# Attention: the row maximum over eight slots as one reduce, with the node matrix made ahead of it

### What does this kernel compute?

```python
def _L0_gnn_ref(feat, efeat, W_msg, b_msg, W_attn, b_attn, src, dst):
    w_m = (efeat @ W_msg + b_msg).reshape(E, in_f, -1)
    w_a = (efeat @ W_attn + b_attn).reshape(E, in_f, -1)
    h_src = feat[src][:, :, None]
    e1 = w_m * h_src
    e2 = w_a * h_src
    seg_max = jax.ops.segment_max(e2, dst, num_segments=N)
    ex = jnp.exp(e2 - seg_max[dst])
    denom = jax.ops.segment_sum(ex, dst, num_segments=N)
    attn = ex / denom[dst]
    ft = jax.ops.segment_sum(e1 * attn, dst, num_segments=N)
    return ft.sum(axis=1)
```

### What was edited?

The three two-input maxima (8 slots to 4, to 2, to 1) with their buffer `higher` and their semaphore are replaced by one `tensor_reduce` that reads `pair` with the slot axis innermost. The comparison that makes `same` stands before it in place of between the first and the second maximum. The new order drops the wait for the block before's `row_peaked`, which guarded `higher`.

```diff
-        higher = ctx.enter_context(nc.sbuf_tensor("higher", [128, 6, FEATS, FEATS], F32))
...
-        halved, sums_begun = sem("halved"), sem("sums_begun")
+        sums_begun = sem("sums_begun")
...
                     if is_block(n):
 
+                        dve.wait_ge(facts_in[u], 16 * q + 16)
+                        at_least(dve, summed, n - 2)
+                        v.tensor_tensor(same[u][:, :], row_facts[u][:, 1, :], m.own_end[:, bass.ds(n, 1)].broadcast_to([128, 128]), ALU.is_equal).then_inc(nodes_marked, 1)
                         dve.wait_ge(vec_made, 2 * (n + 1))
                         dve.wait_ge(act_made, NA * (n + 1))
                         at_least(dve, peak_turned, n - 2)
-                        at_least(dve, row_peaked, n)
-                        v.tensor_tensor(higher[:, 0:4, :, :], pair[u][:, 0:4, :, 0, :], pair[u][:, 4:8, :, 0, :], ALU.max).then_inc(halved, 1)
-
-                        dve.wait_ge(facts_in[u], 16 * q + 16)
-                        at_least(dve, summed, n - 2)
-                        v.tensor_tensor(same[u][:, :], row_facts[u][:, 1, :], m.own_end[:, bass.ds(n, 1)].broadcast_to([128, 128]), ALU.is_equal).then_inc(nodes_marked, 1)
-                        dve.wait_ge(halved, 2 * n + 1)
-                        v.tensor_tensor(higher[:, 4:6, :, :], higher[:, 0:2, :, :], higher[:, 2:4, :, :], ALU.max).then_inc(halved, 1)
-                        dve.wait_ge(halved, 2 * n + 2)
-                        v.tensor_tensor(row_peak[u][:, :].rearrange("p (i o) -> p i o", o=FEATS), higher[:, 4, :, :], higher[:, 5, :, :], ALU.max).then_inc(row_peaked, 1)
+                        v.tensor_reduce(row_peak[u][:, :].rearrange("p (i o) -> p i o", o=FEATS), pair[u][:, :, :, 0, :].rearrange("p s i o -> p i o s"), X, ALU.max).then_inc(row_peaked, 1)
```

### What did one profiled run look like?

How to read it: one execution, slowest core, us unless ns; L and a number is a source line. 1 busy time by engine, 2 the same in 40 slices (tenths; PEclk the granted TensorE clock), 3 DMA queues, 4 the chain that set the end, 5 groups by cost and what they waited for, 6 DMA issues and landing times. The chain is left out here.

```text
span 2948.5 us, 39224 instructions
## 1 busy us (share of the span) xinstructions
PE 2388.1 (81%) x9092; PEld 1171.1 (40%) x9170; DVE 2489.5 (84%) x3363; ACT 2042.4 (69%) x5934; POOL 1888.3 (64%) x1796
## 2 busy tenths in 40 slices
PE   1278888888888878888888866999999569999991
PEld 1133334333333333343444444444444234444440
DVE  8389889999989989999999967888888648888884
ACT  0378888888888888888888844666666246666661
POOL 7777777777777777773111042777777267777743
PEclk9599999999999999999999975999999779999995
DMA  3233332333333333332222134444433133333320
GB/s 80 57 89 99 93 95 82 95 96 96 96 96 96 95 96 87 90 99 87 67 65 65 58 110 94 103 103 103 100 101 92 31 89 93 92 92 92 91 77 19
DMA packets 172707, 255.02 MB, mean 86 GB/s; under 512 B 48608, under 2 KB 120377, under 8 KB 172382
## 3 DMA queue, kind: packets, MB, share of 16 engines
q1 hardware_dynamic: 108404, 194.54, 20.0%
q0 software_dynamic: 64224, 59.61, 10.6%
HBM read 170.62 MB, written 83.27 MB: 86 GB/s over the span
## 5 line engine op out<-in xcount | busy, mean ns | idle before, releaser
L709 POOL DMA_INDIRECT record<-in_x,edge_in x757 | 874.0, 1155 | 230.7 <-issue 228.2
L1654 POOL DMA_INDIRECT got<-projected,message_at x720 | 694.4, 964 | 284.0 <-issue 217.9
L871 PE MATMUL banks<-pair,same_node 128*128 128x512 f32 x1722 | 818.9, 605 | 0.0
L776 ACT ACTIVATE pair<-banks,runs 128x32 f32<-128x32 f32 x3936 | 724.7, 336 | 71.0 <-PE banks L883 70.5
L1687 PE MATMUL banks<-hot,x_parts 128*128 128x512 bf16 x2730 | 644.3, 380 | 35.1 <-ACT hot L1721 30.3
L959 DVE TENSOR_TENSOR pair<-banks,runs 128x1536 f32<-128x1536 f32 x246 | 430.4, 1749 | 5.9 <-PE banks L892 5.2
L1687 PEld LDWEIGHTS banks<-hot,x_parts 128*128 128x128 bf16 x2808 | 276.5, 102 | 380.8 <-issue 123.7
L871 PEld LDWEIGHTS banks<-pair,same_node 128*128 128x128 f32 x1722 | 324.5, 194 | 257.3 <-issue 246.9
L1717 ACT ACTIVATE distance<-layer_facts,minus_line 128x1024 bf16<-128x1024 f16 x312 | 341.0, 1140 | 26.0 <-DMA layer_facts<-fact_table 22.7
L1787 DVE SCALAR_TENSOR_TENSOR typed<-layer_facts,group_no,banks 128x512 f32<-128x512 uint8 x312 | 233.2, 747 | 136.8 <-PE banks L1695 129.3
L724 POOL DMA_INDIRECT runs<-records,facts x123 | 139.8, 1137 | 296.7 <-DVE pair L959 267.1
(11 more groups left out here) (335 smaller groups left out, 2955.9 us busy)
## 6 DMA issues: line engine op xcount, KB each, us to landing
layer_facts<-fact_table SPq DMA_DIRECT2D x156, 512.0 KB, 3.7
row_sums<-stored SPq DMA_DIRECT2D x123, 256.0 KB, 2.0
records<-record SPq DMA_DIRECT2D x32, 816.0 KB, 4.8
row_facts_at<-row_table SPq DMA_DIRECT2D x123, 128.0 KB, 3.0
row_peaks<-run_rows SPq DMA_DIRECT2D x123, 128.0 KB, 2.7
record<-in_x,edge_in POOLq DMA_INDIRECT x806, 2.4
got<-projected,message_at POOLq DMA_INDIRECT x720, 2.4
edge_in<-in_edges SPq DMA_DIRECT2D x32, 216.0 KB, 2.8
```

The lines of the kernel that those rows point to most:

```text
L709: pool.indirect_dma_start(m.record[t][:, c, X_AT:X_AT + FEATS], None, d.x, bass.IndirectOffsetOnAxis(m.edge_in[t][:, c, FEATS:FEATS + 1], ...
L776: last = a.activation(pair[u1][:, s, f, :, :].rearrange("p c o -> p (c o)"), made[:, (f - low) * 2 * FEATS:(f - low + 1) * 2 * FEATS], ACT ...
L871: last = t.matmul(sums_ps[:, :], same_first[v][:, :] if s == 0 else same[v][:, :], pair[v][:, s, :, :, :].rearrange("p i c o -> p (i c o)" ...
L1654: pool.indirect_dma_start(got[i][:, s, :], None, m.projected[k], bass.IndirectOffsetOnAxis(m.message_at[:, n, s:s + 1], 0)).then_inc(got_i ...
```

### How long did it take before?

| | before |
|---|---|
| median of 3 runs | 2955.12 us (2945.53 to 2960.26) |
| span of the profiled execution | 2948.5 us |
| VectorE busy | 2489.5 us (84%) |
| TensorE matmul busy | 2388.1 us (81%) |
| ScalarE busy | 2042.4 us (69%) |
| GpSimd busy | 1888.3 us (64%) |
| 400 to 1300 us (attention, chunks loaded) | VectorE 827.75, TensorE 743.59, ScalarE 756.84, GpSimd 709.38 of 900 us |
| 1500 to 1700 us (attention, no chunks left) | VectorE 189.21, TensorE 170.65, ScalarE 165.91, GpSimd 24.58 of 200 us |

### What was predicted before the run?

VectorE was taken to bound the attention stage; with 1.5 us more a block, 93 x 0.9 + 30 x 1.3 = 123 us, less other slack, gave 115 us more: 3070 us, between 2985 and 3160.

### Did it help?

The kernel now needs 1.8% more time.

The kernel with the change takes 3005.69 us (3004.12 to 3006.84, four runs) against 2954.95 us before, measured beside it: a ratio of 1.0183, 95% interval 1.0166 to 1.0199. It is slower by 51 us, where 115 us were forecast. The profiled execution of after has a span of 3004.0 us.

The account below looks back on a forecast made before the run.

Parts of the forecast that it names:

- What bounds: Attention stage, 400 to 1300 us: VectorE bounds, busy 828 of 900 us, a block taking some 12.9 us.
- The order, put at nothing: Node matrix in each attention block: same work moved ahead, its inputs long there; no time term given.
- The price of the reduce: New reduce on VectorE: 1.7 ns a value, 3.6 us for 2048, so 1.3 to 2.1 us more a block.
- half rate: Upper estimate for the new reduce of 2048 values on VectorE: up to 4.4 us.
- a fixed price of a short reduce: Rival: message stage's extra 80 ns are fixed, the long reduce takes 2.3 us, time 2950 us; within 0.5%, chance 0.13.
- What is given back: VectorE's waits for gathered runs and turned peaks: about 0.9 us a block, 0.6 counted; little in the last 30 blocks.

Follow-up runs that it names:

- two-input filler: Kernel before, tree and order kept, plus an unused two-input maximum of 1216 neighbouring values ahead of the tree: 3072.42 us, 1.0425 of before.

### Why the prediction missed: the direction was right, the size was not

**The main cause of the outcome.** The reduce takes 3644 ns where three maxima took 2318 ns, because it reads values 2 KB apart: with the same reduce over neighbouring values it took 2280 ns, and the kernel 2919.05 us in place of 3005.69 us. Those 1.33 us on VectorE are 163 us over 123 blocks. Only 51 us show, since VectorE had waited before, mostly for GpSimd's gathers and for the peaks that TensorE turns. The new order alone, with the three maxima kept, makes the kernel 37 us faster. That the time would rise, and why, the prediction had right. What it put too low is how much of the 1.33 us is given back.

**What bounds.** The prediction said that VectorE bounds the attention stage, from 828 us busy of 900. This step failed for the kernel before in the stretch in which chunks load, some 93 of the 123 blocks. There GpSimd was never free: between 400 and 1200 us its gathers and the 0.30 us between them filled the whole 800 us. With one gather in eight left out, and nothing changed on VectorE, the kernel before took 2904.83 us, 0.9842 of its time. With the change VectorE does bound there, with 791.75 of 800 us busy.

**The order, put at nothing.** The prediction said that the node matrix is the same work, moved ahead, and gave the move no term. This failed too: with the order alone the kernel took 2910.87 us, 0.9872 of before. The feature gathers fell from 1157 to 1056 ns in the mean, as fewer were held up beside VectorE's two-input operations, and a block from 12.99 to 12.52 us, near VectorE's own pace. Before, all 38 gathers that began beside the first maximum from 400 to 1200 us were held up; in the new order 17 of 64 were, as most of the others began at its end. Why the gathers fall there in this order is open.

**The price of the reduce.** The prediction took 1.7 ns a value from a short reduce in the message stage, 3.6 us, and for the sum 1.5 us more a block, between that and a half rate. (It used a fixed part of 143 ns; 278 ns for 128 values, less 1.04 ns each, leave 145 ns, which changes nothing.) The mechanism and the first number were right, 3.64 us, and its rival, a fixed price of a short reduce, falls; the sum should have kept to the row, 1.33 us. A step of 16 bytes (3803 ns) is at least as dear as one of 2 KB. The Trainium skill, page "SBUF — State Buffer", section "Door 1: The DMA port swizzle", says that SBUF is read in lines of 16 bytes and that each access to a new line pays; the trace agrees: 2280 ns for neighbours, four of which share such a line, and 3803 ns where each value has a line of its own.

**What is given back.** This is the term that was mis-sized most. The prediction counted 0.6 us a block while chunks load, and little after, though VectorE's idle time in the profile before, 72 of 900 us and 11 of 200 us, is 1.0 and 0.65 us a block. In the first stretch a block grew by 13.34 - 12.99 = 0.35 us in place of 0.9: of the 1.33 us, 1.0 is given back. With the run of the order alone this splits into 0.47 us that the order gains (12.99 to 12.52) and 13.34 - 12.52 = 0.82 us that the reduce costs in that order; the reduce in the old order was not run. In the last 30 blocks a block grew by 0.67 us in place of 1.3: VectorE had been busy for only 189.38 of 200 us there, as it waited 10.1 us for the turned peaks, and afterwards for 200.00. The sum 93 x 0.35 + 30 x 0.67 = 53 us is close to the measured 51 us. Of the 70 us by which the forecast's sum was higher, 16 us are the price of the reduce; the rest is what is given back.

**How VectorE holds up GpSimd.** An added operation of 1.41 us ahead of the three maxima, whose result nobody uses, cost 124 us with two inputs in SBUF and 70 us with one. The Trainium skill, page "SBUF — State Buffer", section "Who interferes with whom", says that a VectorE instruction with two SBUF inputs contends with a GpSimd instruction that reads SBUF; the trace agrees: of the gathers from 400 to 1200 us, the 38 that began beside the first maximum of the kernel before took 1.39 to 2.73 us, and the 180 beside the long reduce 0.94 or 0.95 us. The same section tells of a probe in which a `tensor_tensor` did not stall a DMA, and infers that issuing one needs only the write interface of the shared port; for these gathers, which read their offsets from SBUF, the measurement decides, and they are held up.

### What carries over to other kernels?

An engine that is 92% busy, as VectorE was here, does not set the pace if another fills its time with work and the fixed gaps between its instructions: add both, for every engine, before naming the one that bounds. The reduce whose inner step left the neighbouring words cost 1.6 to 1.7 times the contiguous one, so a tree of maxima that read runs of neighbouring values is the cheaper maximum here; the better kernel was the tree with only the order changed (2910.87 us). Where GpSimd gathers all the time, the kind of VectorE's operations (one input in SBUF or two), and their order, count beside their length.

### What did the runs show of the hardware?

- A gather's issue on GpSimd takes 0.94 us. Where it begins beside an operation of VectorE with two inputs in SBUF, it mostly ends some 0.82 us after that operation, or after a later one like it: it took up to 2.73 us in the kernel before, and up to 4.09 us with the two-input filler. The means of the feature gathers were 1048 to 1279 ns over the kernels. VectorE's own operations did not lengthen in turn (the first maximum 1210 ns in the kernel before, 1221 ns with the order alone).
- A reduce of 2048 float32 values took 2280 ns over neighbours, 3803 ns at a step of 16 bytes and 3644 ns at 2 KB.
